# Reading only the rows in use from an indirect table read, in a fused attention and mixture-of-experts kernel

## The diff under test

The indirect DMA in `read_ids` had 128 partitions of destination and of row indices for both sets. Now its destination and its row indices have 20 partitions for the early set and 71 for the late one, the number of jobs in the set. The cast reads the same partitions as before. The destination's address, the row length of 4 KB, the semaphores and the order of all instructions stay.

```diff
@@ -89,7 +89,7 @@
         idf = tab[0:LATE, 3 * NJ:3 * NJ + 128]
         XGA = sb("XGA", [128, 2 * ROW])
         zt = XGA[:, 0:448].bitcast(i32)
-        idi = [XGA[:, 0:128 * WIDE].bitcast(i32), blk(18, 2).bitcast(i32)]
+        idi = [XGA[0:EARLY, 0:128 * WIDE].bitcast(i32), blk(18, 2)[0:LATE, :].bitcast(i32)]
         XG = [XGA[:, n * ROW:(n + 1) * ROW] for n in range(2)]
@@ -449,12 +449,12 @@
             def read_ids(late):
-                lo = ET if late else 0
+                lo, nj = (ET, LATE) if late else (0, EARLY)
                 hi = T if late else ET
                 p.wait_ge(dscat[late], 16 * (hi - lo))
                 p.wait_ge(s["rt"], rows_made[late])
                 p.indirect_dma_start(idi[late], None, ixr,
-                                     bass.IndirectOffsetOnAxis(ap=rowi[:, 0:1], axis=0)).then_inc(did[late], 16)
+                                     bass.IndirectOffsetOnAxis(ap=rowi[0:nj, 0:1], axis=0)).then_inc(did[late], 16)
@@ -1137,7 +1137,7 @@
                 v.wait_ge(did[late], 16)
-                v.tensor_copy(idf[0:nj, :], idi[late][0:nj, :].rearrange("p (c o) -> p c o", o=WIDE)[:, :, 0]).then_inc(s["rt"], 1)
+                v.tensor_copy(idf[0:nj, :], idi[late].rearrange("p (c o) -> p c o", o=WIDE)[:, :, 0]).then_inc(s["rt"], 1)
```

## The program it belongs to

```python
def attn(x, w_qkv, w_swiglu, w_out):          # x: [8, 1024, 512]
    q, k, v = split(rms_norm(x) @ w_qkv.T, 3)
    q, k = rms_norm(q), rms_norm(k)
    w = exp(k)
    y = sigmoid(q) * cumsum(w * v, axis=1) / (cumsum(w, axis=1) + 1e-06)
    u, g = split(y @ w_swiglu.T, 2)
    return x + (u * silu(g)) @ w_out.T

def ffn(h, weight, bias, router_weight, router_bias):   # 8 experts, 512x512
    scores = softmax(h @ router_weight.T + router_bias)
    _, topk_idx = top_k(scores, 2)
    y = einsum('th,ehk->tek', h, weight) + bias
    return take_along_axis(y, topk_idx[:, :, None], axis=1).sum(axis=1)

x = x + attn(layernorm(x), ...)
x = x + ffn(layernorm(x), ...)
```

## Where the time went without the edit

| | |
|---|---|
| time, median of 3 runs (lowest to highest) | 1609.96 us (1609.55 to 1610.0) |
| time of the profiled execution | 1609.96 us |
| its span in the trace | 1608.2 us |
| granted TensorE clock, mean | 0.994 |
| TensorE matmuls busy | 1569.2 us (98%) |
| VectorE busy | 1214.9 us (76%) |
| GpSimd busy | 992.7 us (62%) |
| ScalarE busy | 569.7 us (35%) |
| chain that ended last | PE 89%, DVE 3%, DMA 2% |
| DMA queue of GpSimd (q0 software_dynamic) | 16896 packets, 35.43 MB, 6.3% of 16 engines |
| DMA queue of SyncE (q1 hardware_dynamic) | 123482 packets, 230.65 MB, 40.7% of 16 engines |

### One profiled run, no edit

How to read it: one execution, slowest core, us unless ns; L and a number is a source line. 1 busy time by engine, 2 the same in 40 slices (tenths; PEclk the granted TensorE clock), 3 DMA queues, 4 the chain that set the end, 5 groups by cost and what they waited for, 6 DMA issues and landing times.

```text
span 1608.2 us, 26590 instructions
## 1 busy us (share of the span) xinstructions
PE 1569.2 (98%) x7987; PEld 1287.1 (80%) x7987; DVE 1214.9 (76%) x2438; ACT 569.7 (35%) x1088; POOL 992.7 (62%) x1253
## 2 busy tenths in 40 slices
PE   8899999999999999999999999999999989998998
PEld 5788888888888888888888888877888867877886
DVE  7777778877887788778777877898787766665665
ACT  4333333333333333333333333333333323333433
POOL 3546666686667566766776677647665546765663
PEclk9999999999999999999999999999999999999999
DMA  6343443334333334333433343333432858699884
GB/s 210 118 140 138 165 142 119 123 131 156 125 125 124 127 121 149 119 119 119 145 119 119 118 145 120 132 131 120 158 106 100 291 199 319 202 386 379 305 321 176
DMA packets 140517, 267.78 MB, mean 167 GB/s; under 512 B 18938, under 2 KB 24186, under 8 KB 140378
## 3 DMA queue, kind: packets, MB, share of 16 engines
q1 hardware_dynamic: 123482, 230.65, 40.7%
q0 software_dynamic: 16896, 35.43, 6.3%
HBM read 322.01 MB, written 109.37 MB: 268 GB/s over the span
## 4 chain that ended last, share of the span: by engine, by line
PE 89%; DVE 3%; DMA 2%; SPq 1%; issue 1%; POOL 1%; ACT 0%; POOLq 0%; DVEq 0%; ACTq 0%
PE pU L1358 4%; PE pO L1360 4%; PE pO L1358 4%; PE pO L1359 4%; PE pK L1358 4%; PE pV L1358 4%; PE pG L1358 4%; PE pG L1360 4%; PE pK L1360 4%; PE pK L1359 3%; PE pG L1359 3%; PE pV L1359 3%; PE pV L1360 3%; PE pQ L1358 3%; PE pQ L1360 3%; PE pQ L1359 3%
## 5 line engine op out<-in xcount | busy, mean ns | idle before, releaser
L795 DVE RECIPROCAL B<-B 128x512 f32<-128x512 f32 x64 | 214.6, 3353 | 2.2
L395 POOL TENSOR_SCALAR sa<-ss,hinv,ep 128x1 f32<-128x1 f32 x128 | 44.1, 344 | 238.8 <-ACT B L587 238.1
L409 POOL TENSOR_TENSOR F<-B,F 128x512 fp32r<-128x512 f32 x64 | 82.5, 1289 | 133.0 <-ACT F L609 133.0
L823 DVE SCALAR_TENSOR_TENSOR B<-B,nm,pO 128x512 f32<-128x512 f32 x64 | 47.8, 747 | 146.6 <-PE pO L1360 146.6
L480 POOL DMA_INDIRECT out_dram<-B,tab x91 | 94.7, 1041 | 93.0 <-DVE B L877 71.5
L440 POOL TENSOR_TENSOR R<-B,R 128x512 fp32r<-128x512 f32 x112 | 142.2, 1290 | 0.0
L435 POOL TENSOR_TENSOR B<-B 128x512 f32<-128x512 f32 x112 | 141.5, 1286 | 0.0
L1358 PE MATMUL pK<-R,F 128*128 128x512 f32 x256 | 107.0, 418 | 2.0 <-DVE F L755 2.0
L1358 PE MATMUL pG<-R,F 128*128 128x512 f32 x256 | 106.4, 415 | 1.4 <-POOL F L409 1.4
L1358 PE MATMUL pU<-R,F 128*128 128x512 f32 x256 | 106.4, 416 | 0.0
L1358 PE MATMUL pV<-R,F 128*128 128x512 f32 x256 | 101.4, 396 | 1.5 <-DVE B L769 1.5
(11 more groups left out here) (259 smaller groups left out, 4536.2 us busy)
## 6 DMA issues: line engine op xcount, KB each, us to landing
R<-pair_weights SPq DMA_DIRECT2D x93, 2048.0 KB, 11.1
pair_weights<-R SPq DMA_DIRECT2D x112, 512.0 KB, 3.9
B<-in_wm SPq DMA_DIRECT2D x112, 256.0 KB, 3.2
B<-pair_biases SPq DMA_DIRECT2D x93, 256.0 KB, 11.8
x_scratch<-B SPq DMA_DIRECT2D x64, 264.0 KB, 2.1
B<-in_x SPq DMA_DIRECT2D x64, 256.0 KB, 3.8
token_scratch<-XGA SPq DMA_DIRECT2D x40, 224.0 KB, 4.0
B<-in_xt SPq DMA_DIRECT2D x32, 256.0 KB
```

The source lines that it names most:

```text
L395: p.tensor_scalar(sa[:, r, j:j + 1], ss[:, r, j:j + 1], hinv[:, 0:1], ep[:, r:r + 1], ALU.mult, ALU.add).then_inc(s[f"ra{j}"], 1)
L409: p.tensor_tensor(fr(3)[0], DD, fr(2)[1], ALU.subtract).then_inc(s["yl"], 1)
L795: v.reciprocal(DD, DD).then_inc(s["rec"], 1)
L823: v.scalar_tensor_tensor(out=X1[i % 2], in0=XX[i % 4], scalar=nm[:, r:r + 1], in1=pO[:, :], op0=ALU.subtract, op1=ALU.add).then_inc(s["x1" ...
```

## Forecast, written ahead of the run

TensorE was taken to set the pace in both stretches; early gain 0, late gain half of at most 0.8 us, GpSimd's issue and bytes off the path: 1610.0 - 0.4 = 1609.6 us, range 1608.4 to 1625.

## Measured

The edit cost 0.79% of the run time.

| | before | after |
|---|---|---|
| time, median (lowest to highest) | 1609.96 us (1609.14 to 1611.06, 5 runs) | 1622.49 us (1621.84 to 1623.29, 5 runs) |
| span of the profiled execution | 1608.2 us | 1618.9 us |
| granted TensorE clock, mean | 0.994 | 0.992 |
| late read, issue to landing | 7.5 us | 17.0 us |
| TensorE's wait at the late transpose | 0.2 us | 12.6 us |

The ratio is 1.0079, with a 95% interval from 1.0063 to 1.0093: the kernel became slower. It moves 0.67 MB less in all, and GpSimd's queue has 912 packets more.

A forecast was written before the change was run, and what follows sets the result against it.

The forecast's parts named there:

- Fewer bytes land sooner, worth 0.4 us: Late transpose and the matmul behind it: the smaller read lands earlier; half of the 0.8 us winnable is counted.
- the 1.0 us wait near the early read: Around the early read: TensorE's only wait, 1.0 us for another VectorE cast, so an earlier landing is worth 0.
- The rival: Late read: 71 rows go through one DMA engine, kernel about 1624 us; chance somewhat over one in three.
- 24 us for the read: Late read on one engine: 284 KB would need about 24 us instead of 7.5.
- 17 us of standing still: Late transpose, with the read on one engine: TensorE would stand for about 17 us.
- up to 4.6 us won back from the later waits for pair data: After the late transpose: TensorE could win back up to 4.6 us where it now waits for pair data.
- At most 0.8 us to win: Late transpose and next matmul: waits of 0.23 and 0.56 us are the only gaps the read can own.

## Review

### Why the prediction was wrong

**The main cause.** With 71 rows the late indirect read, which fetches the token ids of the later 71 jobs, used one DMA engine instead of 16, and TensorE stood waiting for it. The same kernel with 72 rows in that read took 1611.2 us (ratio to before 1.0006), with 71 rows 1622.5 us. The read landed after 7.5 us with 128 rows, 8.0 with 72, 10.0 with 74 and 17.0 with 71, and TensorE's wait at the transpose of the ids was 0.2, 1.1, 4.3 and 12.6 us. The largest divisors up to 16 of these counts are 16, 12, 2 and 1, so the rows for each engine are 8, 6, 37 and 71. The landing follows the rows of one engine, not the size of the read: 74 rows landed sooner than 71. (Between 6 and 8 rows an engine the order of the landings is the other way round, by 0.5 us in single traces.) With only the late read cut to 71 rows the kernel took 1622.9 us, so the late read alone makes the whole effect.

**Two independent signs that it was one engine.** With 71 rows, after the weight loads had ended, the trace shows a flat 25 GB/s at a DMA share of 0.06 of 16 engines for nearly 8 us, and with 74 rows 49 GB/s. And the packets count it: in every run GpSimd's queue had as many packets as before, less the rows left out, plus short packets: each idle DMA engine has as many of them as one working engine has rows. For 20 rows on 10 engines and 71 on one that is 12 + 1065 (6 x 2 and 15 x 71), less 165 rows: 912 more, and measured were 17808 - 16896 = 912. With 72 and 74 rows late, with the early read alone cut, and with the late one alone cut, it came out just as exactly (16768, 17264, 16800 and 17904 packets). What the short packets are for is open; only their number is shown.

**"Fewer bytes land sooner, worth 0.4 us": the step that failed.** The prediction took the late read's landing as no longer than before, since the change adds nothing, and asked only how little a shorter wait could bring. For the early read this held (7.2 to 6.9 us, and with only the early read cut to 20 rows the kernel took 1611.6 us, ratio 1.0006). For the late read the landing grew by 9.5 us, and the kernel became 12.5 us slower. (The prediction also names the 1.0 us wait near the early read as one for a cast; VectorE's instruction there is an addition. And the rows left out are 165 of 4096 bytes, 0.68 MB and not 0.66. Neither changes its sum.)

**The rival had the mechanism, and got too small a chance.** The prediction named one engine for 71 rows, priced it at about 1624 us, and gave all slower outcomes together 0.38. Its range of 1608.4 to 1625 us holds the measured 1622.5 us only through this rival; the forecast itself, 1609.6 us, was 12.9 us too low. The Trainium skill, "DMA: Bandwidth & Descriptors", section "Why a DMA increments its semaphore by 16 and not by 1", states the rule of the largest divisor up to 16 for hardware and software queues, with an exception for some direct copies. The traces agree with the rule for an indirect read at 20, 71, 72, 74 and 128 rows. That no number from 2 to 16 divides 71 was known when the forecast was made. The row count and the slack of the wait behind it, 0.2 us before, were what the forecast should have been built on.

**The rival's terms.** Its time came near the measured one in part by luck, as errors on either side cancelled. Its own terms add to 1622.4 to 1627 us (1610 and 17, less 0 to 4.6), and it named 1624. It had 24 us for the read, from a load of 1024 KB in 5.5 us on 16 engines; 17.0 us were measured. By an estimate, the 64 KB of each engine take 2.6 us of that load at 25 GB/s, so over half its time does not grow with the bytes of an engine. It had 17 us of standing still; 12.6 were seen. It had up to 4.6 us won back from the later waits for pair data; those waits shrank by 0.9 us (5.3 to 4.4). The loads of pair weights could not get ahead while TensorE stood still: SyncE issued none between 1348.7 and 1365.9 us, where the kernel before issued five. And it had no term for the clock: TensorE's granted clock was 1.00 before the wait and 0.50 (1.2 of 2.4 GHz) in it and for 3 to 4 us after, where matmuls took 0.63 us instead of 0.39. The second job behind the transpose began at 1369.78 us after the change, and in TensorE's timeline of the kernel before here:

```profile
1359.16 0.48 PE L1505 MATMUL pQ<-R,F 128*128 x1
```

So from transpose to that job the gap between the two kernels grew from 9.1 us (1364.20 - 1355.11) to 10.6; the 1.5 us between are the clock's. The end of the span is 10.7 us later, although the pair waits shrank. The clock fell once more: the one wait of 3.7 us for pair data, longer than any of the three before (2.5, 2.1 and 0.7 us, all followed by full clock), was followed by some 3 us of matmuls at half clock.

```profile
1454.03 0.79 PE L1505 MATMUL pK<-R,F 128*128 x1 [3.67 <-DMA B<-pair_biases]
1454.62 0.63 PE L1506 MATMUL pK<-R,F 128*128 x1
```

From the start of that job's first matmul to that of its twelfth, 4.0 us passed, against 2.6 us at full clock. That is 1.4 us lost, more than the 0.9 us saved. The medians differ by 12.5 us, and the profiled execution was the fastest of its kernel (1620.67 us), so about 2 us of the difference are not seen in its trace. The five timed executions had a mean granted clock of 0.989 or 0.990, the profiled one 0.992. Where they lost the time is not shown.

**Why the wait grew by 12.4 us and the transpose came only 9.1 us later.** Before, TensorE ran from 1336 to 1342 us at a granted clock of 0.52 after a 2.1 us wait; after the change the clock stayed at 1.00 there behind an equal wait (stretches of the kernel before, then after; the clock is the third number from the right):

```profile
1336.00:1342.00 6.00, 6.00 (x17) 4.75 (x18) 2.97 (x7) 0.00 (x0) 4.78 (x5) 0.52 1.06 396
```

```profile
1336.00:1342.00 6.00, 6.00 (x32) 4.93 (x32) 4.41 (x9) 1.35 (x3) 4.58 (x5) 1.00 1.06 398
```

So it came to the transpose about 3.3 us earlier, and stood there longer. The stretch lies ahead of the late read, which was issued at 1346.8 us, and it does not go with the length of the early one: with the early read at 20 rows and the late one at 128, 72 and 74 the clock in it was 0.50, 0.68 and 0.72, and with the early one at 128 and the late one at 71 it was 1.00. So neither read explains it; what does is open. It does say that the 0.2 us of waiting seen before hung on that stretch. By an estimate, a TensorE at full clock there would have waited some 3 us for the unchanged read (0.2 + 3.3, less the 0.4 us by which the read was issued earlier). "At most 0.8 us to win" was therefore too low a bound, though no read of 128 or 72 rows won anything that the runs can tell.

### What to carry to other kernels

When a DMA is cut to the rows in use, look at the divisors of the new count first: 71 rows took 17.0 us to land where 72 took 8.0 and 128 took 7.5. Pad to a count with a large divisor up to 16 (72 and 128 rows were tried here), above all where the next step waits for the landing without slack. In this trace one DMA engine working alone showed as a DMA share of 0.06 with a flat 25 GB/s.

### What the runs showed of the hardware that was not expected

- In these runs an indirect read on fewer than 16 DMA engines added short packets (under 512 B), for each idle engine one for each row of a working one: 1065 for 71 rows on one engine, 518 for 74 on two, 24 for 72 on twelve, 12 for 20 on ten.
- GpSimd's own time for the late read rose too: 0.99 us with 128 rows, 1.29 with 72, 1.40 with 74, 1.84 and 2.27 in the two kernels with 71. For the early read, 20 rows on ten engines, it did not (1.05 us against 1.12 with 128 rows).
- What GpSimd issued behind the slow read was slow as well: three scatters landed after 14.8 us (median) instead of 6.0.
- A 12.6 us wait of TensorE cost more than itself: the half clock behind it cost another 1.5 us in this trace, and one of 3.7 us was followed by half clock too.
